# A two-layer graph network on one core: the order of the last two runs, and where four tiles of x lie

## The chip, the core and the metric

The kernel runs on one NeuronCore of one Trainium2 chip. TensorE (PE in the profile) multiplies matrices; VectorE (DVE), ScalarE (ACT) and GpSimd (POOL) do the elementwise work; SyncE (SP) issues all DMAs. Each engine takes its own instructions strictly in the order in which the program lists them and meets the others through semaphores, so a wait also holds whatever is listed behind it. The metric is the time of one execution in microseconds (us), as the median of several. Engines' busy times say little here by themselves; what counts is which wait ends last.

## The reference

There are 16 batches `x[b]` of 1024 nodes by 512 features and one 0/1 matrix `adj` (1024x1024). Two layers, each added to its input:

```python
h = relu(layernorm(x)); g = h @ W
e = leaky_relu(s1[:, None] + s2[None, :]) * adj      # s1, s2: g times the halves of a
x = x + elu(softmax(e) @ g + beta * g)               # layer 0
h = relu(layernorm(x))
x = x + (adj @ h) @ weight + bias                    # layer 1
```

The products must keep about float32 accuracy, so each operand is split into two float16 parts, "hi" and "lo", and a product is three matmuls (hi·hi, hi·lo, lo·hi), or two where `adj` is exact in float16.

## The kernel before

A batch is 8 tiles of 128 rows. Each passes through three stages, and iteration r of the program works on stage 0 of batch r, stage 1 of batch r-1 and stage 2 of batch r-2. Iterations 4 to 15 are a loop; 0 to 3 and the last two, r = 16 (stage 1 of batch 15, stage 2 of batch 14) and r = 17 (stage 2 of batch 15), are written out. Within an iteration the order on each engine is written by hand: every kind of step has a list of slots for its 8 tiles (`Times`), and each engine walks through the slots. A slot is no time, it only orders; the iteration has 1121 of them.

TensorE has four kinds of groups, each of 8 tiles in two halves of four, and each half uses the four PSUM banks `sums[0..3]`:

- `ATT` (L1009, operands PT and h): h times the attention rows, 24 matmuls a tile.
- `GW` (L1009, operands gT and w): that times W, "W's product", 12 matmuls a tile. It waits for `gT_lo_ready` of its whole half.
- `Y` (L1015, L1021): adjacency times the second layer's h, 16 matmuls a tile. The first half of batch 15's `Y` is split: 32 matmuls over tiles 0 to 3 of h ("early", after `h1_lo` of tiles 0 to 3), then the rest ("late", after `h1_lo` of all 8).
- `OUT` (L1009, operands yT and w): times the second weight, 12 matmuls a tile.

In r = 16 the order on TensorE is ATT 15 (rest of half 0), Y 14, OUT 14 half 0, GW 15 half 0, ATT 15 half 1, OUT 14 half 1, GW 15 half 1; in r = 17 it is Y 15 and OUT 15. Before it fills a bank, a group waits until the group before it in that order has had this bank emptied (`bank_free`; `blocks` is that order): ATT's by gT_lo, GW's by the elu, Y's by yT_lo, OUT's by RESULT.

The other engines carry each product on:

- after ATT: `GT_HI` (ACT, L709) and `GT_LO` (DVE, L885) split the result.
- after GW: `ELU_EXP` (ACT, L714), `ELU` (DVE, L890, L892), `ADD_X` (POOL, L639: x1 = x + elu), `STATS1` (DVE, L940, L942), and once per half `RSTD1` (POOL, L625, L628) and `SHIFT1` (DVE, L833); then per tile `RELU1` (ACT, L756), `H1_HI` (ACT, L752), `H1_LO` (POOL, L646). `h1` has two buffers, so RELU1 of tile n waits for H1_LO of tile n-2. RELU1 and all behind it in a half needs the statistics of its four tiles.
- after Y: `YT_HI` (ACT, L719), `YT_LO` (DVE, L897). After OUT: `RESULT` (DVE, L903), which also needs `ADD_BIAS` (POOL, L652), and `STORE` (SP, L565).

The x of a batch is loaded twice. Stage 0 reads it into `x_in`, four buffers for eight tiles (tile n in buffer n % 4). `RELOAD_X` (SP, L568) brings it again into `x1[:, n]`, once the result of the batch before has been stored from there (`stored[n]`). `TURN` (SP, L580) is the DMA transpose of the attention rows into PT, behind `ROWS_LO` (DVE, L908).

Of the kernel before, what the change touches and what calls it, by code (L numbers as in the profile page):

```python
# [8 lines left out]
ALU = mybir.AluOpType  # L9
# [22 lines left out]
class Times:  # L32
# [5 lines left out]
    def __init__(self, times, *at_start):  # L38
        self.times, self.at_start = times, at_start

    def of(self, b):
        if isinstance(b.number, int) and b.number < len(self.at_start):
            at_start = [time - SLOTS * b.number for time in self.at_start[b.number]]
            return at_start + self.times[len(at_start):]
        return self.times
# [101 lines left out]
              [2857])  # L147
# [31 lines left out]
                 [2889, 2893, 2953, 2983, 3277, 3307, 3387, 3391])  # L179
# [13 lines left out]
              [3121, 3472])  # L193
# [3 lines left out]
               [3150, 3482])  # L197
# [3 lines left out]
              [3153, 3271, 3308, 3386, 3485, 3499])  # L201
# [3 lines left out]
              [3223, 3315, 3320, 3403, 3494])  # L205
# [3 lines left out]
              [3230, 3334, 3400, 3457])  # L209
# [97 lines left out]
def two_layers(nc, x, adj, W, a, beta, weight, bias, out):  # L307
# [23 lines left out]
    with ExitStack() as ctx:  # L331
# [203 lines left out]
        def _(sp):  # L535
            def tile_of(tensor, b, n):
                return tensor[bass.ds(b.number, 1), n * P:(n + 1) * P, :].rearrange("o p c -> (o p) c")
# [75 lines left out]
        def _(pool):  # L613
# [57 lines left out]
        def _(act):  # L671
# [29 lines left out]
            def step(b, time):  # L701
# [83 lines left out]
        def _(dve):  # L785
# [90 lines left out]
            def step(b, time):  # L876
# [286 lines left out]
```

## Times and profile before

| | us |
|---|---|
| median of 3 runs | 1869.58 |
| lowest and highest | 1868.17, 1872.12 |
| the profiled execution, its own time | 1869.94 |
| its span, first to last instruction | 1868.1 |
| PE busy in the span | 1800.2 (96%) |
| DVE, ACT, POOL busy | 1447.8, 1049.4, 793.4 |
| chain that ended last: share of PE | 88% |

All positions below are microseconds from the start of the span. A matmul's row shows 0.38 us, but they are pipelined: in a dense run each starts 0.216 us after the one before it (56.99 us for 264). The last iteration but one, r = 16, begins on TensorE at about 1706; its OUT 14 half 1 begins at 1785.4, and the program ends at 1868.1.

### The profile page before, as it was taken

How to read it: one execution, taken by the hardware profiler on the slowest of the kernel's cores; microseconds unless marked ns; L12 is line 12 of the kernel's file. 1: busy time of each engine (PE TensorE's matmuls, PEld its weight loads, DVE VectorE, ACT ScalarE, POOL GpSimd, SP SyncE). 2: the span in 40 equal slices, each digit the busy share in tenths (PEclk: the TensorE clock that was granted, in tenths of full speed). 3: DMA queues.
4: the chain of work that ended last, by engine and by line, in shares of the span. 5: the costliest groups of instructions: out<-in, count | busy, mean ns of one | idle time of the engine just before them, and what ended most of it. 6: DMA issues, size and time to landing. Idle time of an engine off the chain costs nothing.

```text
span 1868.1 us, 26221 instructions
## 1 busy us (share of the span) xinstructions
PE 1800.2 (96%) x8331; PEld 821.6 (44%) x8331; DVE 1447.8 (78%) x2461; ACT 1049.4 (56%) x1600; POOL 793.4 (42%) x648
## 2 busy tenths in 40 slices
PE   3887999999999999999999999999999999999989
PEld 1333444444444444444444444444444444444434
DVE  7998988887877878887787878778887788886332
ACT  4877665655646456565656556555564646645231
POOL 2255254543525434353543525444353543536141
PEclk9998999999999999999999999999999999999989
DMA  6987954646354462654546365453744456264211
GB/s 197 220 173 171 225 126 113 158 100 167 107 144 130 123 181 66 162 147 105 155 119 165 91 147 147 118 165 84 161 129 126 136 136 171 67 153 118 68 45 46
DMA packets 380211, 250.38 MB, mean 134 GB/s; under 512 B 313104, under 2 KB 313104, under 8 KB 380048
## 3 DMA queue, kind: packets, MB, share of 16 engines
q1 hardware_dynamic: 380048, 248.32, 52.6%
q8 instruction: 88, 1.44, 0.3%
q14 instruction: 75, 0.61, 0.1%
HBM read 139.20 MB, written 33.55 MB: 92 GB/s over the span
## 4 chain that ended last, share of the span: by engine, by line
PE 88%; SPq 3%; DVE 2%; POOL 1%; issue 1%; DMA 1%; ACT 0%; DVEq 0%; ACTq 0%; POOLq 0%
PE sums L1009 63%; PE sums L1015 12%; PE sums L1021 12%; SPq L559 1%; SPq L580 1%; SPq L589 1%; PE s_rows L979 1%; DMA PT<-rows_lo 1%; POOL x L639 0%; DVE elu L890 0%; DVE stats_of L961 0%; POOL h_lo L646 0%; DVE rows_lo L908 0%; DVE elu L892 0%; DMA x_in<-in_x_dram 0%
## 5 line engine op out<-in xcount | busy, mean ns | idle before, releaser
L1009 PE MATMUL sums<-PT,h_hi 128*128 128x512 f16 x1792 | 533.0, 379 | 0.4 <-DMA PT<-rows_lo 0.4
L1009 PE MATMUL sums<-PT,h_lo 128*128 128x512 f16 x896 | 339.6, 379 | 0.0
L658 POOL TENSOR_TENSOR h_lo<-h,h_hi 128x512 f16<-128x512 f32 x128 | 167.1, 1306 | 398.1 <-ACT h_hi L767 398.1
L639 POOL TENSOR_TENSOR x<-x,elu 128x512 f32<-128x512 f32 x128 | 171.2, 1342 | 368.4 <-DVE elu L892 195.9
L1009 PEld LDWEIGHTS sums<-PT,h_hi 128*128 128x128 f16 x1792 | 175.0, 98 | 212.6 <-issue 1.3
L1015 PE MATMUL sums<-adjT_hi,h_hi 128*128 128x512 f16 x1024 | 245.8, 382 | 18.0 <-POOL h_lo L646 17.2
L1021 PE MATMUL sums<-adjT_hi,h_lo 128*128 128x512 f16 x1024 | 244.9, 381 | 0.0
L646 POOL TENSOR_TENSOR h_lo<-h,h_hi 128x512 f16<-128x512 f32 x128 | 169.4, 1326 | 119.0 <-ACT h_hi L752 119.0
L1009 PE MATMUL sums<-w_hi,yT_hi 128*128 128x512 f16 x512 | 194.0, 379 | 0.0
L1009 PE MATMUL sums<-w_lo,yT_hi 128*128 128x512 f16 x512 | 194.0, 379 | 0.0
L1009 PE MATMUL sums<-w_hi,yT_lo 128*128 128x512 f16 x512 | 194.0, 379 | 0.0
L908 DVE SCALAR_TENSOR_TENSOR rows_lo<-probs,scale,rows_hi 128x1024 f16<-128x1024 f32 x120 | 157.6, 1314 | 35.1 <-ACT rows_hi L727 28.8
L756 ACT ACTIVATE h<-x,shift,rstd 128x512 f32<-128x512 f32 x128 | 103.1, 807 | 144.2 <-DVE shift L833 123.1
L714 ACT ACTIVATE elu<-sums,z_rows 128x512 f32<-128x512 f32 x128 | 87.4, 685 | 154.5 <-PE sums L1009 150.6
L652 POOL TENSOR_TENSOR x<-x,bias_rows 128x512 f32<-128x512 f32 x128 | 173.8, 1371 | 0.0
L1009 PE MATMUL sums<-w_hi,gT_hi 128*128 128x512 f16 x448 | 169.8, 379 | 0.0
L1009 PE MATMUL sums<-w_lo,gT_hi 128*128 128x512 f16 x448 | 169.8, 379 | 0.0
L1009 PE MATMUL sums<-w_hi,gT_lo 128*128 128x512 f16 x448 | 169.8, 379 | 0.0
L929 DVE SCALAR_TENSOR_TENSOR probs<-s_rows,s,probs 128x1024 f32<-128x1024 f32 x120 | 153.4, 1278 | 14.2 <-ACT probs L743 12.8
L772 ACT ACTIVATE h<-x_in,shift,rstd 128x512 f32<-128x512 f32 x120 | 95.7, 807 | 121.6 <-DVE s L954 61.8
L1015 PEld LDWEIGHTS sums<-adjT_hi,h_hi 128*128 128x128 f16 x1024 | 100.4, 98 | 136.8 <-POOL h_lo L646 17.9
L1021 PEld LDWEIGHTS sums<-adjT_hi,h_lo 128*128 128x128 f16 x1024 | 100.7, 98 | 122.5 <-issue 2.9
(126 smaller groups left out, 2894.9 us busy)
## 6 DMA issues: line engine op xcount, KB each, us to landing
adj_in<-in_adj_dram SPq DMA_DIRECT2D x128, 512.0 KB, 3.9
x<-in_x_dram SPq DMA_DIRECT2D x128, 256.0 KB, 3.2
out_dram<-x SPq DMA_DIRECT2D x128, 256.0 KB, 2.4
x_in<-in_x_dram SPq DMA_DIRECT2D x120, 256.0 KB, 3.4
h_hi<-in_adj_dram SPq DMA_DIRECT2D x4, 512.0 KB, 4.9
PT<-rows_hi SPq DMA_TRANSPOSE x128, 3.5
PT<-rows_lo SPq DMA_TRANSPOSE x128, 3.3
h_lo<-in_adj_dram SPq DMA_DIRECT2D x4, 512.0 KB, 5.5
```

Of the source, the lines that this page charges most:

```text
L639: pool.tensor_tensor(x1[:, n, :], x1[:, n, :], elu[:, n % 2, :], ALU.add).then_inc(x1_ready, 1)
L646: pool.tensor_tensor(h1_lo[:, n, :], h1[:, n % 2, :], h1_hi[:, n, :], ALU.subtract)\
L652: pool.tensor_tensor(x1[:, n, :], x1[:, n, :], bias_rows[:, :], ALU.add).then_inc(x1_bias_ready, 1)
L658: pool.tensor_tensor(h0_lo[:, b.parity, n, :], h0_of(b, n), h0_hi[:, b.parity, n, :], ALU.subtract)\
L714: act.activation(elu[:, n % 2, :], sums[n % 4][:, :], ACT.Exp, scale=z_rows[:, b.parity, n:n + 1])\
L756: act.activation(h1[:, n % 2, :], x1[:, n, :], ACT.Relu, bias=shift1[:, n:n + 1], scale=rstd1[:, n:n + 1]).then_inc(h1_ready, 1)
L772: act.activation(h0_of(b, n), x1[:, n, :] if b.first else x_in[:, n % 4, :], ACT.Relu, bias=shift0[:, n:n + 1], scale=rstd0[:, n:n + 1]).t ...
L908: dve.scalar_tensor_tensor(rows_lo[:, n % 2, :], probs_of(b, n), p_scale, rows_hi[:, n % 2, :], ALU.mult, ALU.subtract).then_inc(rows_lo_r ...
L929: dve.scalar_tensor_tensor(own, s2_rows[b.parity][:, :], s1[:, b.parity, n:n + 1], own, ALU.add, ALU.max)\
L1009: last = pe.matmul(bank, stationary, moving, start=(j == 0), stop=(j == len(pairs) - 1))
L1015: pe.matmul(sums[d][:, :], h1_hi[:, j, cols], adjT_hi[:, j, rows], start=(start and j == tiles[0]), stop=False)
L1021: last = pe.matmul(sums[d][:, :], h1_lo[:, j, cols], adjT_hi[:, j, rows], start=False, stop=(stop and j == tiles[-1]))
```

## The change

Each `Times` gets a further argument, `at_end`: slots for batches 14 and 15 in the last two iterations, counted from the start of r = 16 (slots of the loop stay). All engines get new orders there. On TensorE r = 16 becomes: ATT 15 (rest of half 0), Y 14, OUT 14 half 0, GW 15 half 0, ATT 15 half 1, **GW 15 half 1, OUT 14 half 1**, then Y 15 and OUT 15. `bank_free` follows it: OUT 14 half 1 waits for the elu of GW 15 half 1, and Y 15 for RESULT of OUT 14 half 1.

For tiles 4 to 7 of batch 15 the second load of x is dropped. Their x is what layer 0 read into `x_in`, and ADD_X, STATS1, RELU1, ADD_BIAS, RESULT and STORE work on it there; ADD_X then waits for `h0_ready` in place of `x_reloaded`.

```diff
+        if isinstance(b.number, int) and b.number >= BATCHES - 2:
+            left = self.at_end[b.number - BATCHES + 2]
+            return self.times[:len(self.times) - len(left)] + [time + SLOTS * (BATCHES - b.number) for time in left]
...
 ROWS_LO:  +  at_end=([], [0, 8, 21, 27])
 TURN:     +  at_end=([], [0, 3, 27, 61])
 ATT:      +  at_end=([], [0, 1, 193, 245, 297, 349])
 GT_HI:    +  at_end=([], [0, 9, 10, 248, 300, 351, 403])
 GT_LO:    +  at_end=([], [1, 5, 6, 11, 289, 312, 359, 411])
 GW:       +  at_end=([], [89, 115, 141, 167, 419, 445, 471, 497])
 ELU_EXP:  +  at_end=([], [118, 144, 254, 259, 448, 474, 500, 526])
 ELU:      +  at_end=([], [126, 159, 261, 279, 456, 481, 507, 533])
 ADD_X:    +  at_end=([], [137, 170, 273, 291, 478, 493, 519, 545])
 STATS1:   +  at_end=([], [151, 271, 296, 304, 517, 543, 551, 559])
 RSTD1:    +  at_end=([], [314, 568])
 SHIFT1:   +  at_end=([], [324, 578])
 RELU1:    +  at_end=([3, 5], [326, 357, 384, 414, 581, 588, 614, 641])
 H1_HI:    +  at_end=([2, 4, 7], [364, 391, 409, 423, 595, 621, 647, 653])
 H1_LO:    +  at_end=([0, 1, 3, 4], [371, 398, 416, 441, 602, 628, 654, 666])
 ADD_BIAS: +  at_end=([2, 5, 6, 7, 8, 9, 10], [428, 452, 465, 577, 678, 690, 703, 716])
 Y:        +  at_end=([2, 3, 4, 5, 6, 7, 8, 9], [710, 727, 744, 761, 779, 813, 848, 883])
 OUT:      +  at_end=([10, 12, 37, 63, 523, 549, 575, 601], [917, 943, 969, 995, 1021, 1047, 1073, 1099])
 RESULT:   +  at_end=([23, 40, 66, 92, 580, 587, 604, 630], [946, 972, 998, 1024, 1049, 1075, 1101, 1127])
 STORE:    +  at_end=([22, 57, 87, 100, 588, 595, 612, 638], [954, 980, 1006, 1032, 1058, 1084, 1110, 1136])
...
+        def x1_of(b, n):
+            return x_in[:, n % 4, :] if b.last and n >= TH else x1[:, n, :]
...
                 for n in tiles_at([] if b.first else RELOAD_X.of(b), time):
+                    if b.last and n >= TH:
+                        continue
...
-                    pool.wait_ge(x_reloaded[n], b.count(16, 16))
-                    pool.tensor_tensor(x1[:, n, :], x1[:, n, :], elu[:, n % 2, :], ALU.add).then_inc(x1_ready, 1)
+                    if b.last and n >= TH:
+                        pool.wait_ge(h0_ready, b.count(T, n + 1))
+                    else:
+                        pool.wait_ge(x_reloaded[n], b.count(16, 16))
+                    pool.tensor_tensor(x1_of(b, n), x1_of(b, n), elu[:, n % 2, :], ALU.add).then_inc(x1_ready, 1)
```

The lists above are joined to their names for reading; LOAD_ADJ, SCORES, LEAKY, MASK, EXP, DIAGONAL, ROWS_HI, RECIP, YT_HI, YT_LO and RELOAD_X have such lists too, and the other uses of `x1[:, n, :]` named above become `x1_of(b, n)`.

## Rows read from the trace of the kernel before

**Rows 1.** Waits of PE, from 1640 us to the end: us in total, times, longest.

```profile
PE sums L1015 <- POOL h_lo L646: 7.4, 1, 7.4
```

**Rows 2.** The chain that ended last, from 1600 us: start us, us, what.

```profile
1744.17 56.99 PE sums L1009 x264
...
1864.87 0.75 DVE x L903
```

**Rows 3.** Timeline of PE around its wait: start us, us, instructions [idle before].

```profile
1805.95 0.38 PE L1009 MATMUL sums<-w_hi,gT_lo 128*128 128x512 f16 x1
1813.71 1.89 PE L1015 MATMUL sums<-adjT_hi,h_hi 128*128 128x512 f16 x4 [7.38 <-POOL h_lo L646]
...
1823.22 1.03 PE L1015 MATMUL sums<-adjT_hi,h_hi 128*128 128x512 f16 x4
```

**Rows 4.** Windows: busy (x instructions) of PE, PEld, DVE, ACT, POOL; granted clock, DMA, GB/s.

```profile
1816.00:1819.00 3.00, 3.00 (x9) 1.06 (x7) 0.00 (x0) 2.93 (x5) 2.51 (x3) 0.50 0.00 0
1819.00:1820.00 1.00, 1.00 (x7) 0.40 (x5) 0.00 (x0) 0.35 (x1) 0.79 (x2) 1.00 0.03 8
```

**Rows 5.** Timeline of PE: the first matmul of OUT 14 half 1.

```profile
1785.44 0.38 PE L1009 MATMUL sums<-w_hi,yT_hi 128*128 128x512 f16 x1
```

**Rows 6.** Timeline of ACT in the last 90 us.

```profile
1780.47 0.69 ACT L709 ACTIVATE gT_hi<-sums,scale 128x512 f16<-128x512 f32 x1 [4.49 <-PE sums L1009]
1785.65 0.69 ACT L709 ACTIVATE gT_hi<-sums,scale 128x512 f16<-128x512 f32 x1 [4.49 <-PE sums L1009]
1789.09 1.52 ACT L756 ACTIVATE h<-x,shift,rstd 128x512 f32<-128x512 f32 x2 [2.76 <-DVE shift L833]
...
1792.46 0.81 ACT L756 ACTIVATE h<-x,shift,rstd 128x512 f32<-128x512 f32 x1 [1.33 <-POOL h_lo L646]
1793.18 0.61 ACT L752 ACTIVATE h_hi<-h 128x512 f16<-128x512 f32 x1
1798.60 0.69 ACT L714 ACTIVATE elu<-sums,z_rows 128x512 f32<-128x512 f32 x1 [4.80 <-PE sums L1009]
...
1806.37 0.69 ACT L714 ACTIVATE elu<-sums,z_rows 128x512 f32<-128x512 f32 x1
```

**Rows 7.** Timeline of DVE, the same stretch.

```profile
1781.19 0.75 DVE L885 SCALAR_TENSOR_TENSOR gT_lo<-sums,scale,gT_hi 128x512 f16<-128x512 f32 x1 [2.68 <-ACT gT_hi L709]
1788.24 0.75 DVE L903 SCALAR_TENSOR_TENSOR x<-sums,o_scales,x 128x512 f32<-128x512 f32 x1 [6.30 <-PE sums L1009]
1788.90 0.15 DVE L833 SCALAR_TENSOR_TENSOR shift<-mean,rstd 128x4 f32<-128x4 f32 x1
...
1810.10 0.69 DVE L940 BATCH_NORM_STATS2 stats_of<-x 128x6 f32<-128x512 f32 x1 [0.24 <-POOL x L639]
1810.89 0.18 DVE L942 BATCH_NORM_AGGREGATE mean<-stats_of 128x2 f32<-128x6 f32 x1
1812.57 1.11 DVE L833 SCALAR_TENSOR_TENSOR shift<-mean,rstd 128x4 f32<-128x4 f32 x1 [1.49 <-POOL rstd L628]
```

**Rows 8.** Timeline of POOL, the same stretch.

```profile
1791.21 1.16 POOL L646 TENSOR_TENSOR h_lo<-h,h_hi 128x512 f16<-128x512 f32 x1 [10.01 <-ACT h_hi L752]
1793.87 1.16 POOL L646 TENSOR_TENSOR h_lo<-h,h_hi 128x512 f16<-128x512 f32 x1 [1.51 <-ACT h_hi L752]
1800.61 1.26 POOL L639 TENSOR_TENSOR x<-x,elu 128x512 f32<-128x512 f32 x1 [5.58 <-DVE elu L892]
...
1811.51 1.02 POOL L628 TENSOR_TENSOR rstd<-var,minus_half 128x4 f32<-128x4 f32 x1
1812.50 1.15 POOL L646 TENSOR_TENSOR h_lo<-h,h_hi 128x512 f16<-128x512 f32 x1
```

**Rows 9.** Timeline of SP's queue, the last turn of batch 15's attention rows.

```profile
1754.05 1.33 SPq L580 DMA_TRANSPOSE PT<-rows_lo  x1
```

**Rows 10.** Timeline of PE near the start: the matmul after an idle of 2.10 us.

```profile
55.72 0.38 PE L1009 MATMUL sums<-w_hi,PT 128*128 128x512 f16 x1 [2.10 <-DMA PT<-h_lo]
```

**Rows 11.** Timeline of PE near the start: the matmul after an idle of 2.26 us.

```profile
119.39 0.61 PE L1009 MATMUL sums<-w_hi,PT 128*128 128x512 f16 x1 [2.26 <-DVE elu L892]
```

More of the change, by code:

```diff
@@ L32, with __init__ @@
 class Times:
-    def __init__(self, times, *at_start):
-        self.times, self.at_start = times, at_start
+    def __init__(self, times, *at_start, at_end=([], [])):
+        self.times, self.at_start, self.at_end = times, at_start, at_end
     def of(self, b):
@@ L146 @@
               [1919],
-              [2857])
+              [2857],
+              at_end=([], [22]))
 ATT = Times([1048, 1100, 1152, 1204, 1756, 1807, 1859, 1911],
@@ L178 @@
                  [1755, 1872, 1955, 2002, 2019, 2032, 2141, 2145],
-                 [2889, 2893, 2953, 2983, 3277, 3307, 3387, 3391])
+                 [2889, 2893, 2953, 2983, 3277, 3307, 3387, 3391],
+                 at_end=([], [53, 91, 113, 126, 958, 1036, 1062, 1088]))
 ADD_X = Times([1676, 1685, 1687, 1716, 2005, 2013, 2051, 2074],
@@ L192 @@
               [2188, 2366],
-              [3121, 3472])
+              [3121, 3472],
+              at_end=([], [314, 568]))
 SHIFT1 = Times([1972, 2231],
@@ L196 @@
                [2219, 2385],
-               [3150, 3482])
+               [3150, 3482],
+               at_end=([], [324, 578]))
 RELU1 = Times([1973, 2002, 2013, 2123, 2199, 2223, 2260, 2266],
@@ L200 @@
               [2222, 2242, 2297, 2326, 2387, 2394, 2428, 2442],
-              [3153, 3271, 3308, 3386, 3485, 3499])
+              [3153, 3271, 3308, 3386, 3485, 3499],
+              at_end=([3, 5], [326, 357, 384, 414, 581, 588, 614, 641]))
 H1_HI = Times([2003, 2032, 2086, 2154, 2213, 2248, 2262, 2285],
@@ L204 @@
               [2231, 2251, 2306, 2346, 2407, 2423, 2437, 2451],
-              [3223, 3315, 3320, 3403, 3494])
+              [3223, 3315, 3320, 3403, 3494],
+              at_end=([2, 4, 7], [364, 391, 409, 423, 595, 621, 647, 653]))
 H1_LO = Times([1826, 1942, 2029, 2200, 2262, 2315, 2361, 2453],
@@ L208 @@
               [2268, 2313, 2325, 2353, 2414, 2430, 2444, 2458],
-              [3230, 3334, 3400, 3457])
+              [3230, 3334, 3400, 3457],
+              at_end=([0, 1, 3, 4], [371, 398, 416, 441, 602, 628, 654, 666]))
 ADD_BIAS = Times([2037, 2522, 2590, 2604, 2680, 2682, 2764, 2885],
@@ L212 @@
                  [2375, 2616, 2773, 2878, 2907, 2994, 3255, 3280],
-                 [3308])
+                 [3308],
+                 at_end=([2, 5, 6, 7, 8, 9, 10], [428, 452, 465, 577, 678, 690, 703, 716]))
 Y = Times([2376, 2411, 2448, 2484, 2519, 2553, 2588, 2627],
           [1431, 1448, 1465, 1483, 1500, 1534, 1573, 1608],
-          [2486, 2521, 2556, 2590, 2627, 2662, 2696, 2731])
+          [2486, 2521, 2556, 2590, 2627, 2662, 2696, 2731],
+          at_end=([2, 3, 4, 5, 6, 7, 8, 9], [710, 727, 744, 761, 779, 813, 848, 883]))
 YT_HI = Times([2428, 2463, 2527, 2627, 2631, 2648, 2663, 2665],
               [1469, 1485, 1507, 1517, 1537, 1601, 1634, 1645],
-              [2524, 2558, 2593, 2628, 2664, 2699, 2733, 2788])
+              [2524, 2558, 2593, 2628, 2664, 2699, 2733, 2788],
+              at_end=([12, 15, 16, 18, 19, 21, 22, 23], [729, 747, 764, 781, 816, 850, 885, 920]))
 YT_LO = Times([2476, 2485, 2536, 2615, 2620, 2637, 2639, 2647],
               [1476, 1526, 1541, 1547, 1596, 1608, 1663, 1693],
-              [2530, 2590, 2641, 2648, 2681, 2706, 2772, 2805])
+              [2530, 2590, 2641, 2648, 2681, 2706, 2772, 2805],
+              at_end=([10, 14, 16, 17, 18, 19, 20, 24], [736, 753, 771, 788, 823, 857, 952, 978]))
 OUT = Times([2661, 2687, 2714, 2741, 3084, 3109, 3135, 3161],
             [1643, 1671, 1699, 1725, 1751, 1777, 1805, 1831],
-            [2768, 2794, 2822, 2848, 3196, 3222, 3248, 3274])
+            [2768, 2794, 2822, 2848, 3196, 3222, 3248, 3274],
+            at_end=([10, 12, 37, 63, 523, 549, 575, 601], [917, 943, 969, 995, 1021, 1047, 1073, 1099]))
 RESULT = Times([2640, 2695, 2710, 2750, 3083, 3113, 3149, 3157],
                [1699, 1707, 1761, 1780, 1805, 1897, 1934, 1987],
-               [2811, 2850, 2878, 2920, 3225, 3261, 3296, 3333])
+               [2811, 2850, 2878, 2920, 3225, 3261, 3296, 3333],
+               at_end=([23, 40, 66, 92, 580, 587, 604, 630], [946, 972, 998, 1024, 1049, 1075, 1101, 1127]))
 STORE = Times([2562, 2661, 2741, 2832, 2986, 3094, 3107, 3161],
               [1707, 1829, 1868, 1959, 1993, 1998, 2006, 2023],
-              [2819, 2859, 2927, 2957, 3233, 3269, 3361, 3365])
+              [2819, 2859, 2927, 2957, 3233, 3269, 3361, 3365],
+              at_end=([22, 57, 87, 100, 588, 595, 612, 638], [954, 980, 1006, 1032, 1058, 1084, 1110, 1136]))
 LOAD_A = [12]
@@ L755, in step @@
                     at_least(act, h1_lo_ready, b.count(T, n + 1 - 2))
-                    act.activation(h1[:, n % 2, :], x1[:, n, :], ACT.Relu, bias=shift1[:, n:n + 1],
+                    act.activation(h1[:, n % 2, :], x1_of(b, n), ACT.Relu, bias=shift1[:, n:n + 1],
                                    scale=rstd1[:, n:n + 1]).then_inc(h1_ready, 1)
```

25 lines of the change are left out of this document (21 added, 4 removed), and 34 rows, old and new, of tables (ADD_X, ATT, DIAGONAL, ELU).

## The prediction, made before the kernel was run

> **What bounds the kernel now.** I read the times, then the busy shares, then PE's waits, then the timelines of the engines around the one wait that is left. TensorE is 96% busy and is on 88% of the chain that ended last, so a change of order can only win where PE stands still. From 1640 us to the end PE waits once, 7.4 us, for the subtraction that makes h_lo [rows 1]. The edit touches nothing before about 1706, and all of PE's other waits lie in the first 155 us. So the question is this one wait and what stands in its place.
>
> The wait lies between the two last iterations. The last matmul of GW 15 half 1 starts at 1805.95; dense spacing is 56.99 / 264 = 0.216 us [rows 2], so the next could start at 1806.17, but the first of Y 15 starts at 1813.71 [rows 3]: 7.54 us lost. It has a second part that no wait shows. After the idle time the granted clock is 0.50, the 1.2 GHz level, up to 1819, and 1.00 (2.4 GHz) behind it [rows 4]. The 32 early matmuls of Y 15 run from 1813.71 to 1823.22 [rows 3]: 9.51 us where 32 x 0.216 = 6.91 would do. That is 2.60 us more. Together the boundary costs 10.14 us.
>
> Why does PE wait there? Everything from GW's end to h1_lo is a chain through four engines, and in front of Y 15 there is nothing else to multiply. Even the early matmuls, which need tiles 0 to 3 alone, wait, because in the hand-written order H1_LO of tile 3 stands behind RSTD1 of half 1: the row of h_lo at 1812.50 follows the rstd at 1811.51 [rows 8].
>
> **What the change removes.** OUT 14 half 1 is 48 matmuls, 48 x 0.216 = 10.36 us, and now lies between GW 15 half 1 and Y 15. I check both halves of Y 15's need against it. Let S be the start of the last ELU_EXP of GW 15 half 1; the last GW matmul starts 0.42 before it (1805.95 against 1806.37 in the trace; the same distance before and after). Then OUT 14 half 1 starts at S - 0.21, early Y can start at S + 10.15 and late Y at S + 10.15 + 6.91 = S + 17.06.
>
> Early Y: H1_LO of tiles 0 to 3 now stands ahead of the ADD_X of half 1 on POOL. By the walk below tile 3 is ready some 7 us before S. It also needs banks: RESULT of tile 4 follows SHIFT1 in DVE's list, at S + 7.3, before S + 10.15; RESULT of tile 7 at about S + 11.1 is wanted at S + 15.3. No wait.
>
> Late Y: the chain of half 1. ELU_EXP to ADD_X takes 1800.61 - 1798.60 = 2.01 and the addition 1.26 [rows 6, 8]. DVE has the statistics of tiles 5 and 6 to do after the last elu, at some 0.89 each, so those of tile 7 start at about S + 3.64. They take 1810.10 to 1811.07 = 0.97 [rows 7]: S + 4.61. Then var, rstd and the shift: 1811.07 to 1812.53 is 1.46 to rstd's end [rows 8]; the shift starts 0.04 later, but lasts 1.11 and ends with the POOL instruction that started beside it (1812.50 + 1.15). Now ADD_BIAS of tile 3 stands there, 1.26 by the like addition. So RELU1 starts at S + 4.61 + 2.75 = S + 7.36. The new list has two RELU1 first and then one H1_HI, RELU1, H1_HI in turn. The trace has this pattern in half 0: RELU1 x2 at 1789.09, H1_HI 1790.52, H1_LO 1791.21, RELU1 1792.46 [rows 6, 8], then H1_HI 1793.18 and H1_LO 1793.87 to 1795.03. Carried on to four tiles, with each RELU1 waiting for the H1_LO two tiles back, the last H1_LO ends 9.7 after the first RELU1: S + 17.06. Late Y wants it at S + 17.06. I charge 0.1 us for the semaphore; bounds 0 and 1.5, as such a chain can slip by one instruction of POOL.
>
> The shift beside the addition is one place for the Trainium skill. The rows: 0.15 us for this shift where POOL is idle, 1.11 where a POOL instruction starts 0.07 us ahead of it [rows 7, 8]. "SBUF — State Buffer" (Who interferes with whom) says that a DVE instruction with two SBUF inputs and a GpSimd instruction that reads SBUF share a port, and the second to start is held for all of the first. The trace agrees. Without the hold the chain would end about 1.1 us earlier and the 0.1 would be 0, the rest of the sum unchanged.
>
> **What it adds.** GW 15 half 1 now stands directly behind ATT 15 half 1 and needs its last tile split. PE could go on at 1785.44 [rows 5]. GT_HI of tile 7 starts at 1785.65, as the trace has it [rows 6]; GT_LO starts 1781.19 - 1780.47 = 0.72 behind GT_HI and takes 0.75 [rows 6, 7]; 0.06 to PE (h_lo ends at 1813.65, PE starts at 1813.71). GW starts at 1785.65 + 0.72 + 0.75 + 0.06 = 1787.18: a new wait of 1.74 us. In the kernel before OUT 14 half 1 lay over it.
>
> Does the clock fall in it? An idle of 2.10 us left matmuls starting 0.21 us apart [rows 10], one of 2.26 us left them 0.41 us apart [rows 11]; both come after other gaps. This one is shorter than both and comes after 80 us without a gap, so I take 0. If it falls, I price it by the fall seen at 1813.71: 2.60 us.
>
> GT_HI of tile 7 is no longer alone on ACT: RELU1 of tiles 0 to 2 and H1_HI of tiles 0 and 1 stand ahead of it. I walked them. ELU_EXP of tiles 2 and 3 now stand behind GT_HI 4 (ends 1770.8), their elus end at 1772.7 and 1774.7, the last statistics at 1777.1, rstd at 1778.6; the shift finds POOL idle (0.15); RELU1 0 from 1778.8; GT_HI 6 1780.47 to 1781.16; RELU1 1, H1_HI 0, H1_LO 0 to 1783.65; RELU1 2, H1_HI 1 to 1785.1. GT_HI 7 can start at 1785.65 with 0.55 us to spare. Bounds of this cost: 0, and whatever the chain slips beyond 0.55.
>
> Edits that I price at nothing, with their cover. The second load of tiles 4 to 7 fed additions that waited for the elu, not the load [rows 8]; it has to go, because their stores now come after ADD_X. Steps of r = 16 in front of slot 89 are packed and reordered behind 48 us of PE work. Three can reach PE. H1_LO 7 of batch 14 ends at about 1714.6 by the new lists; Y 14 wants it at 1716.4. GT_LO 3 moves behind the first YT_LO to about 1724.1; Y 14's fourth tile wants its bank at 1726.8. The turn of rows 7 moves behind STORE 14.1 and RELOAD_X 15.0 on SP, which block it for a transfer each; before it was issued at 1754.05 [rows 9], behind as many, and now at 1753 to 1754; the 3.3 us to landing end near 1757.5, and ATT 15 half 1 begins 96 matmuls before 1785.44, at 1764.7. YT_LO 6 and 7 of batch 15 now stand behind one RESULT each, but their banks are wanted about 1 us later still. Loads and stores of SP keep their place behind what they wait for. The end, one RESULT (1864.87, 0.75 us [rows 2]) and a store, is the same.
>
> **Sum.** -7.54 - 2.60 + 1.74 + 0.10 = -8.30 us. The profiled execution took 1869.94 in all, so 1861.64; it lies 0.36 above the median of the three runs, so 1861.3 for the median.
>
> **Rivals.** (a) *The clock falls in the new wait*: the first dozen matmuls of GW 15 half 1 at half speed, +2.6: 1863.9. For it: 2.26 us was enough once. Against: 2.10 was not. Chance 0.13.
> (b) *The late chain or a packed queue slips*: ACT, DVE and POOL now hand over to each other with no slack in front of late Y, and 2 to 3 us in front of Y 14's banks. Each slip is one instruction (1.1 to 1.4 us) or two, with PE idle and perhaps a clock step: 1862.5 to 1866. For it: my two ends meet at S + 17.06. Against: a slip of tens of ns costs as much. Chance 0.14.
> (c) *Nothing gained, or slower: GT_HI 7 behind the half-0 chain.* In the trace SHIFT1 stood behind RESULT of OUT 14's first tile, and RELU1 0 came at 1789.09 [rows 6, 7]. If half 0's statistics were as late as that again, GT_HI 7 would come 6.3 us after it, at 1795.4, PE would wait 9.8 us more and the clock would fall (2.6): 1861.3 + 12.4 = 1873.7. It decides from 0.55 us of slip, and cancels the gain from about 6.3 us of slip on if the clock falls with it. Against: in the new lists SHIFT1 waits for nothing of batch 14. Chance 0.03, and 0.03 more for something between that ends within 0.2%.
> (d) *The change doesn't do what it says*: the lists leave PE's order as it was, or Y 15 keeps waiting as before: 1869.6, or worse by the 1.7. The slots say otherwise. Chance 0.02.
>
> **How the numbers follow.** Forecast 0.65; the rivals 0.13, 0.14, 0.06, 0.02. The floor is the sum without new waits, 1869.58 - 10.14 = 1859.4; runs differ by about 1 us to either side. Range 1859.6 to 1865.0, which takes in (a) and the nearer half of (b). A measurement of this kernel can tell 0.2%, 3.7 us, from no change: faster means below 1865.8, which holds for the forecast, (a) and nearly all of (b): 0.91; same 0.06; slower 0.03.
>
> **What would show it.** In PE's waits of the new kernel: a wait of GW for gT_lo of 1.6 to 1.8 us at about 1786; no wait, or under 1 us, of Y for h_lo behind 1805; granted clock 1.00 throughout the last 80 us; early Y in 6.9 us. RELU1 2 on ACT ends before ATT 15's last tile does. PE's last matmul about 8.3 us earlier, the tail behind it unchanged. The forecast is wrong if the clock reads 0.50 behind the new wait, if Y 14 or ATT 15 half 1 wait for a bank or a DMA, or if late Y waits for more than an instruction of POOL.

## The result and the profile after

| | before | changed |
|---|---|---|
| median, us | 1869.42 (6 runs) | 1863.70 (6 runs) |
| lowest and highest | 1868.17, 1872.12 | 1862.03, 1864.37 |
| the profiled execution | 1869.94 | 1864.37 |
| its span | 1868.1 | 1862.5 |

The ratio of the times is 0.9965, with an interval of 0.9954 to 0.9976: faster by 0.35%, 5.7 us where 8.3 were forecast. The time lies in the range; the gain is smaller than the sum. In a second series, on another occasion, the same kernel had a median of 1861.44 beside 1870.65 for the kernel before, ratio 0.9954 (0.9942 to 0.9966), and this is 9.2 us. So the first thing to find out was which part of these numbers belongs to the edit.

PE's waits in the changed kernel from 1640 us to the end, as answer to [rows 1] (us in total, times, longest; lines have moved by 45, so L1054 is the old L1009, L1060 the old L1015):

```profile
PE sums L1054 <- DVE gT_lo L930: 1.7, 1, 1.7
PE sums L1060 <- POOL h_lo L691: 0.3, 1, 0.3
```

The one wait of 7.4 us has become one of 1.7 in another place and one of 0.3 in the old place. The timeline of PE around both, as answer to [rows 3] and [rows 5]:

```profile
1787.56 0.38 PE L1054 MATMUL sums<-PT,h_lo 128*128 128x512 f16 x1
1789.59 0.38 PE L1054 MATMUL sums<-w_hi,gT_hi 128*128 128x512 f16 x1 [1.66 <-DVE gT_lo L930]
...
1810.31 1.03 PE L1060 MATMUL sums<-adjT_hi,h_hi 128*128 128x512 f16 x4
...
1817.63 1.04 PE L1060 MATMUL sums<-adjT_hi,h_hi 128*128 128x512 f16 x4 [0.25 <-POOL h_lo L691]
```

The next matmul behind 1787.56 could have started at 1787.78, so the new wait costs 1.81 us. Early Y starts at 1810.31 right behind OUT 14, without a wait, and its 32 matmuls could end at 1810.31 + 6.91 = 1817.22; late Y starts at 1817.63, 0.41 later. The windows (busy of PE, PEld, DVE, ACT, POOL; granted clock, DMA share, GB/s), as answer to [rows 4], show full clock behind both:

```profile
1789.00:1792.00 3.00, 2.41 (x12) 1.14 (x13) 0.45 (x1) 1.51 (x3) 2.74 (x3) 1.00 0.00 0
...
1806.00:1816.00 10.00, 10.00 (x48) 4.58 (x47) 3.96 (x5) 5.22 (x8) 4.82 (x5) 1.00 0.28 106
1816.00:1822.00 6.00, 5.75 (x28) 2.43 (x27) 0.77 (x2) 1.19 (x2) 6.00 (x6) 1.00 0.01 3
```

**Splitting the time at a step that the change doesn't touch.** The last RSTD1 of batch 14 runs on POOL just before the new lists take effect. First the kernel before, then the changed one (timeline of POOL: start us, us):

```profile
1702.03 1.02 POOL L628 TENSOR_TENSOR rstd<-var,minus_half 128x4 f32<-128x4 f32 x1
```

```profile
1704.36 1.02 POOL L669 TENSOR_TENSOR rstd<-var,minus_half 128x4 f32<-128x4 f32 x1
```

Up to this step, in code that is the same in both, the changed execution has lost 2.33 us. From here to the last RESULT, shown for the changed kernel, it takes less:

```profile
1859.28 0.75 DVE L948 SCALAR_TENSOR_TENSOR x_in<-sums,o_scales,x_in 128x512 f32<-128x512 f32 x1 [1.84 <-PE sums L1054]
```

1859.28 - 1704.36 = 154.92 us, where [rows 2] gives 1864.87 - 1702.03 = 162.84. The edit is worth 7.92 us in this pair of profiles, against 8.30 in the sum; 2.33 were lost elsewhere, and 7.92 - 2.33 is the 5.6 by which the spans differ. I call the two parts *head* (start of the span to this rstd) and *tail* (from there to the last RESULT), and every experiment is read by both.

### The profile page after: what moved, and what is told of

Same layout as the page of the kernel before. It is cut to its first block, busy times and chain, and to the rows that moved or that the text cites. A ratio compares the mean times of both kernels' runs of the same rounds, so it can differ in the third digit from the quotient of the medians.

```text
span 1862.5 us, 26217 instructions
## 1 busy us (share of the span) xinstructions
PE 1797.4 (97%) x8331; PEld 820.0 (44%) x8331; DVE 1451.8 (78%) x2461; ACT 1048.5 (56%) x1600; POOL 791.2 (42%) x648
## 4 chain that ended last, share of the span: by engine, by line
PE 83%; DVE 5%; issue 3%; ACT 2%; POOL 2%; SPq 2%; DMA 1%; DVEq 0%; POOLq 0%; ACTq 0%
PE sums L1054 60%; PE sums L1060 11%; PE sums L1066 11%; DVE stats_of L1006 1%; SPq L621 1%; POOL h_lo L691 1%; SPq L598 1%; PE s_rows L1024 1%; POOL x L684 1%; DVE elu L935 1%; POOL x L697 0%; DVE gT_lo L930 0%; DVE shift L878 0%; DVE probs L974 0%; DVE rows_lo L953 0%
## 5 line engine op out<-in xcount | busy, mean ns | idle before, releaser
L1054 PE MATMUL sums<-PT,h_hi 128*128 128x512 f16 x1792 | 533.0, 379 | 0.2
L1054 PE MATMUL sums<-PT,h_lo 128*128 128x512 f16 x896 | 339.6, 379 | 0.0
L684 POOL TENSOR_TENSOR x<-x,elu 128x512 f32<-128x512 f32 x124 | 164.6, 1331 | 364.5 <-DVE elu L937 190.6
L1054 PEld LDWEIGHTS sums<-PT,h_hi 128*128 128x128 f16 x1792 | 174.8, 98 | 212.7 <-issue 2.0
L1060 PE MATMUL sums<-adjT_hi,h_hi 128*128 128x512 f16 x1024 | 244.1, 380 | 13.3 <-POOL h_lo L691 10.9
L1054 PE MATMUL sums<-w_hi,yT_hi 128*128 128x512 f16 x512 | 194.0, 379 | 0.0
L1054 PE MATMUL sums<-w_lo,yT_hi 128*128 128x512 f16 x512 | 194.0, 379 | 0.0
L1054 PE MATMUL sums<-w_hi,yT_lo 128*128 128x512 f16 x512 | 194.0, 379 | 0.0
L1054 PE MATMUL sums<-w_hi,gT_hi 128*128 128x512 f16 x448 | 169.8, 379 | 1.7 <-DVE gT_lo L930 1.7
L1054 PE MATMUL sums<-w_hi,gT_lo 128*128 128x512 f16 x448 | 169.8, 379 | 0.0
L1054 PE MATMUL sums<-w_lo,gT_hi 128*128 128x512 f16 x448 | 169.8, 379 | 0.0
L1060 PEld LDWEIGHTS sums<-adjT_hi,h_hi 128*128 128x128 f16 x1024 | 99.9, 98 | 131.9 <-POOL h_lo L691 11.6
```

The lines of the kernel that those rows point to most:

```text
L684: pool.tensor_tensor(x1_of(b, n), x1_of(b, n), elu[:, n % 2, :], ALU.add).then_inc(x1_ready, 1)
L1054: last = pe.matmul(bank, stationary, moving, start=(j == 0), stop=(j == len(pairs) - 1))
L1060: pe.matmul(sums[d][:, :], h1_hi[:, j, cols], adjT_hi[:, j, rows], start=(start and j == tiles[0]), stop=False)
```

## The experiments

Heads and tails, us, with the medians; the kernels of each series ran on one chip beside the kernel before. "Short waits" are PE's waits for gT_lo in Y between 300 us and the step that splits head and tail, times and total. In the head after_again, split_wait, bias_later and gt_hi_late have the code of the changed kernel, before_again and h_lo_3_sooner that of the kernel before.

| kernel | median | ratio to before, interval | head | tail | short waits |
|---|---|---|---|---|---|
| before | 1869.42 | | 1702.03 | 162.84 | 1, 0.8 |
| changed | 1863.70 | 0.9965 (0.9954 to 0.9976) | 1704.36 | 154.92 | 4, 2.3 |
| after_again | 1861.44 | 0.9954 (0.9942 to 0.9966) | 1703.68 | 154.94 | 3, 2.3 |
| split_wait | 1860.28 | 0.9948 (0.9935 to 0.9961) | 1702.19 | 153.92 | 2, 1.5 |
| bias_later | 1861.86 | 0.9956 (0.9944 to 0.9969) | 1705.09 | 154.51 | 1, 0.7 |
| gt_lo_sooner | 1860.03 | 0.9951 (0.9938 to 0.9964) | 1699.48 | 154.94 | 0 |
| before_again | 1868.81 | 0.9994 (0.9985 to 1.0003) | 1702.02 | 161.71 | 1, 0.7 |
| x_kept_alone | 1870.11 | 1.0001 (0.9991 to 1.0010) | 1700.95 | 163.06 | 2, 1.3 |
| h_lo_3_sooner | 1869.42 | 1.0003 (0.9994 to 1.0012) | 1701.54 | 163.04 | 1, 0.8 |
| gt_hi_late | 1864.69 | 0.9979 (0.9970 to 0.9988) | 1701.35 | 158.27 | 1, 0.6 |
| all_three | 1859.38 | 0.9935 (0.9921 to 0.9948) | 1701.89 | 152.88 | 0 |
| gt_lo_sooner_before | 1868.41 | 0.9988 (0.9979 to 0.9997) | 1701.99 | 162.12 | 0 |

### Is the loss in front of the edit a property of the changed program?

No edit in either: the same two kernels again.

> The changed kernel once more, for a second profile and more times. Where the profile of the kernel before and that of the changed one are laid side by side by the rstd steps of POOL, the changed one is 0.15 to 0.3 us ahead up to 586 us, and 2.33 us behind from 1490 us to 1704 us, before any instruction that the change moved. Theory A (chance): the 2.3 us are stalls of PE behind the passes of the loop, up to 0.85 us each, that fall differently in every execution; this profile then shows another number of them, and the rstd step near 1704 us lies anywhere from 1700 to 1706. Theory B (a property of the changed program): it lies at 1704.4 again, within 0.5, and the median of the kernel is then 8 us of gain less 2 us. In both, the wait of GW for gT_lo is 1.7 us again and late Y waits 0.3 to 0.5 us.

> The kernel before once more, for a second profile. Theory A (chance) expects the rstd step near 1702 us anywhere from 1700 to 1706, with another number of short stalls behind the loop's passes; theory B (a property of each program) expects it at 1702.0 within 0.5. The boundary of the last two iterations costs 10.1 us again: 7.4 us of wait for h_lo and 16 matmuls at the slow level.

The tail of the changed kernel came out the same within 0.02 us. The head lies anywhere from 1699.5 to 1705.1 in the twelve profiles (from 1701.0 to 1705.1 in the nine that leave the loop as it was); the two profiles of the kernel before happen to agree within 0.01. Theory B wanted 1704.4 within 0.5 from the changed program and got 1703.68; gt_hi_late, which has the same program up to this step, has 1701.35, and bias_later 1705.09. A loss of 2 us in every execution is rejected; the ratio of this series, 6.4 to 10.8 us of gain, leaves out the 6 us of theory B too. A smaller mean loss isn't excluded: of the five profiles with the new order and the old loop, four have a later head than every profile of the old order.

before_again brought a surprise in its tail: 161.71 against 162.84. PE waited the same 7.38 us, but the clock came back sooner. Its PE timeline:

```profile
1815.38 1.70 PE L1021 MATMUL sums<-adjT_hi,h_lo 128*128 128x512 f16 x4
1816.91 1.03 PE L1015 MATMUL sums<-adjT_hi,h_hi 128*128 128x512 f16 x4
...
1822.09 1.03 PE L1015 MATMUL sums<-adjT_hi,h_hi 128*128 128x512 f16 x4
```

Four matmuls take the dense 1.03 us from 1816.91 on; in the kernel before they do so only behind 1819. Early Y ran from 1813.70 to 1822.09, 8.39 us instead of 9.51: the low clock cost 1.48 us here and 2.60 there. In x_kept_alone it was 2.83, in gt_lo_sooner_before 1.88 (9.74 and 8.79 us less 6.91), each behind the same 7.38 us of idle. This term of the loss is not a number but a spread, and the gain of the edit has the same spread.

### x kept alone

The changed kernel with every `at_end` list taken out, so with the old order on all engines:

```diff
-                 [2823, 2897, 3030, 3102, 3273, 3369],
-                 at_end=([], [1, 2]))
+                 [2823, 2897, 3030, 3102, 3273, 3369])
...
-        if isinstance(b.number, int) and b.number >= BATCHES - 2:
+        if False:
```

> Changed kernel without the new lists: the order of the kernel before on all engines, but tiles 4 to 7 of batch 15 stay in x_in and are not loaded again. Theory of the prediction (the second load is off the path, its additions wait for the elu): nothing, within 0.2 us from the rstd step near 1702 us to the end, and PE waits 7.4 us for h_lo as before. Rival (the loads take part of the time that the change wins): 1 us or more of gain and a shorter wait.

```profile
PE sums L1029 <- POOL h_lo L660: 7.4, 1, 7.4
```

The wait for h_lo is 7.4 us as before, the tail 163.06 and the ratio 1.0001. The 0.22 us against the kernel before is the clock term just told (2.83 - 2.60 = 0.23). Keeping x brings nothing by itself. It only makes the swap possible, as those tiles' stores now lie behind ADD_X.

### Early Y freed from POOL's order, without the swap

An edit of the kernel before: H1_LO 3 goes ahead of ADD_X 6, and ADD_BIAS 0 behind RSTD1 of half 1.

```diff
+LAST_H1_LO = [1826, 1942, 2029, 2036, 2262, 2315, 2361, 2453]
+LAST_ADD_BIAS = [2190, 2522, 2590, 2604, 2680, 2682, 2764, 2885]
-                for n in tiles_at(H1_LO.of(b), time):
+                for n in tiles_at(LAST_H1_LO if b.last else H1_LO.of(b), time):
-                for n in tiles_at(ADD_BIAS.of(b), time):
+                for n in tiles_at(LAST_ADD_BIAS if b.last else ADD_BIAS.of(b), time):
```

> Kernel before, with H1_LO of batch 15's tile 3 moved ahead of ADD_X 6 on POOL and ADD_BIAS 0 moved behind RSTD1 of half 1, so that early Y is not held by the half-1 chain. The products stay in the old order. Early Y should start near 1807.7 instead of 1813.7 and take 6.9 us. Theory (only work that covers the chain helps; late Y needs tiles 4 to 7): PE then waits about 6 us for h_lo of tile 7, to about 1820.7, the granted clock falls in that wait, and late Y pays the 2.6 us that early Y paid: in all 0 to 0.5 us of gain. Rival (half the loss was POOL's order and can be had without the swap): late Y starts at 1820.7 at full clock, 2.6 us of gain, or more if the chain itself is shorter.

The timeline of PE:

```profile
1807.14 1.04 PE L1017 MATMUL sums<-adjT_hi,h_hi 128*128 128x512 f16 x4 [1.30 <-POOL h_lo L648]
...
1820.40 1.89 PE L1017 MATMUL sums<-adjT_hi,h_hi 128*128 128x512 f16 x4 [6.18 <-POOL h_lo L648]
```

Early Y starts some 6 us sooner, and PE then waits 6.18 us for tile 7, in front of late Y; the first four matmuls behind it take 1.89 us, the slow level. Tail 163.04, ratio 1.0003. The wait moved and kept its price. The order on POOL was what early Y waited for, but not what the boundary cost: late Y needs the chain of half 1 to its end, and with nothing else to multiply PE waits for that instead.

### The new wait removed

```diff
+                    ahead = 3 * (K - 1) if b.last and n == TH else 0
+                    if ahead:
+                        pe.wait_ge(gT_lo_ready, b.count(T, T - 1))
+                        for j, (stationary, moving) in enumerate(terms[:ahead]):
+                            pe.matmul(sums[n % 4][:, :], stationary, moving, start=(j == 0), stop=False)
                     pe.wait_ge(gT_lo_ready, b.count(T, TH * (n // TH + 1)))
```

> Changed kernel, but the first tile of GW 15 half 1 issues its 9 matmuls of the first three gT parts before it waits for the fourth: 9 x 0.216 = 1.94 us lie over the wait of 1.74. Theory of the prediction (the new wait is a plain term of the sum, nothing else holds PE there): no wait of GW for gT_lo above 0.1 us, and PE's last matmul 1.7 us earlier relative to the rstd step near 1704 us. Rival (the chain behind GW sets the end, not PE's count): the last ELU_EXP of GW comes 1.7 us earlier but late Y waits as much longer for h_lo.

PE has no wait for gT_lo there any more, but the tail fell by 1.02 us only (154.94 to 153.92). The rest came back as the rival said, in front of late Y, with 0.8 us of it. PE, then ACT, then POOL:

```profile
1812.36 1.03 PE L1066 MATMUL sums<-adjT_hi,h_lo 128*128 128x512 f16 x4
1814.45 1.04 PE L1060 MATMUL sums<-adjT_hi,h_hi 128*128 128x512 f16 x4 [1.06 <-POOL h_lo L691]
```

```profile
1794.74 0.69 ACT L759 ACTIVATE elu<-sums,z_rows 128x512 f32<-128x512 f32 x1 [3.07 <-POOL x_in L684]
1796.16 0.69 ACT L759 ACTIVATE elu<-sums,z_rows 128x512 f32<-128x512 f32 x1 [0.73 <-PE sums L1123]
```

```profile
1790.73 2.67 POOL L697 TENSOR_TENSOR x<-x,bias_rows 128x512 f32<-128x512 f32 x2
1793.37 2.49 POOL L684 TENSOR_TENSOR x_in<-x_in,elu 128x512 f32<-128x512 f32 x2
```

Late Y could start at 1812.36 + 0.86 = 1813.22; it starts 1.23 later, 0.82 more than in the changed kernel. The additions of tiles 4 and 5 stand behind two ADD_BIAS on POOL, and the third ELU_EXP waits 3.07 us for an elu buffer that the first of them frees. DVE takes the elu of tile 7 behind that of tile 6:

```profile
1796.18 0.75 DVE L937 SCALAR_TENSOR_TENSOR elu<-sums,z_rows,elu 128x512 f32<-128x512 f32 x1
1796.85 0.68 DVE L985 BATCH_NORM_STATS2 stats_of<-x_in 128x6 f32<-128x512 f32 x1
...
1797.73 0.83 DVE L935 TENSOR_SCALAR elu<-elu 128x512 f32<-128x512 f32 x1
```

It starts 1797.73 - 1796.16 = 1.57 us behind its ELU_EXP, where the changed kernel has 1800.90 - 1800.15 = 0.75, and the difference is the 0.82. So POOL's queue, not PE, now carries the chain: a wait is worth only as much as the chain behind it can move up.

### The hold on the shift removed

```diff
-               at_end=([2, 5, 6, 7, 8, 9, 10], [428, 452, 465, 577, 678, 690, 703, 716]))
+               at_end=([2, 5, 6, 7, 8, 9, 10], [428, 452, 465, 605, 678, 690, 703, 716]))
```

> Changed kernel with one slot different: ADD_BIAS of batch 15's tile 3 stands behind H1_LO 4 on POOL instead of directly behind RSTD1 of half 1. Theory (the shift on DVE is held by the POOL instruction that starts beside it): the shift lasts 0.15 us instead of 1.23, RELU1 4 starts 1.1 us earlier behind the rstd, and the 0.4 us that late Y waits are gone: 0.4 us in all. Rival (the shift is slow for another reason, such as the semaphore or the small tile): it still lasts over 1 us and late Y waits 0.3 us or more. The time alone can't tell 0.4 us; the rows can.

DVE and POOL in the changed kernel, then DVE here:

```profile
1806.61 1.23 DVE L878 SCALAR_TENSOR_TENSOR shift<-mean,rstd 128x4 f32<-128x4 f32 x1 [1.49 <-POOL rstd L669]
```

```profile
1806.55 1.27 POOL L697 TENSOR_TENSOR x<-x,bias_rows 128x512 f32<-128x512 f32 x1
```

```profile
1807.35 0.16 DVE L878 SCALAR_TENSOR_TENSOR shift<-mean,rstd 128x4 f32<-128x4 f32 x1 [1.49 <-POOL rstd L669]
```

0.16 instead of 1.23 us, late Y without a wait, tail 154.51: 0.43 less than in after_again. The shift in the changed kernel ends with the addition beside it (1807.84 and 1807.82). One slot of another engine's queue decides it, and the rival (the semaphore or the small tile) falls. The median can't tell 0.4 us (1861.86 against 1861.44 in the same series); the tail can.

### The slip of GT_HI, and the clock

```diff
-               at_end=([], [0, 9, 10, 248, 300, 351, 403]))
+               at_end=([], [0, 9, 10, 248, 300, 351, 424]))
```

> Changed kernel with GT_HI of batch 15's tile 7 moved behind RELU1 3 and H1_HI 3 on ACT. It should start near 1790.0 instead of 1788.0, so that GW 15 half 1 waits 3.7 us instead of 1.7. Theory 1 (a slip of this queue reaches the end one for one, and the clock stays): PE's last matmul 2.0 us later relative to the rstd step near 1704 us. Theory 2 (the granted clock falls in a wait of 3.7 us): 2.0 + 2.6 = 4.6 us later, and GW's first dozen matmuls start 0.43 us apart. Rival 3 (there is slack behind GW): less than 1 us.

```profile
1788.66 0.55 PE L1054 MATMUL sums<-w_hi,gT_hi 128*128 128x512 f16 x1 [3.73 <-DVE gT_lo L930]
1789.01 0.63 PE L1054 MATMUL sums<-w_lo,gT_hi 128*128 128x512 f16 x1
...
1792.29 0.38 PE L1054 MATMUL sums<-w_hi,gT_hi 128*128 128x512 f16 x1
```

```profile
1788.60:1792.00 3.40, 3.33 (x9) 1.16 (x10) 0.00 (x0) 0.00 (x0) 2.87 (x3) 0.52 0.00 0
```

The wait grew by 3.73 - 1.66 = 2.07 us and the clock fell: at 0.52 granted the first nine matmuls take 1792.29 - 1788.66 = 3.63 us instead of 9 x 0.216 = 1.94, which is 1.69 us. Late Y's wait is gone, 0.41 back. 2.07 + 1.69 - 0.41 = 3.35; the tail grew by 158.27 - 154.92 = 3.35. The rival of the prediction in which GT_HI stands behind a slow chain is real at this price: 2 us of slip take 3.3 of the 8 us. Theory 2 was right on the fall and put its size (2.6) too high.

### The short waits behind the loop's passes

```diff
-GT_LO = Times([1146, 1207, 1240, 1254, 1730, 1805, 1958, 1985],
+GT_LO = Times([1146, 1207, 1208, 1254, 1730, 1805, 1958, 1985],
```

> Changed kernel with one slot of the loop different: GT_LO of tile 2 stands directly behind GT_LO 1 on DVE, ahead of LEAKY 6 and ROWS_LO 5. In the changed kernel's profile PE waits four times for 0.7 us for this GT_LO behind a pass of the loop; in that of the kernel before once. Theory: behind a loop pass DVE starts ROWS_LO 4 late enough to be held by a POOL instruction (2.15 us instead of 1.28), and GT_LO 2, queued behind, frees its bank too late. With GT_LO 2 ahead there are no such waits in any pass: Y waits for gT_lo 0 times after 300 us, and the time is 1 to 3 us below that of the changed kernel. Rival (the lost time lies in the loop's jump itself): the waits move to another group and the time stays.

> Kernel before with the one slot of the loop: GT_LO 2 directly behind GT_LO 1. Theory (the short waits behind the loop's passes belong to both kernels and have nothing to do with the change): no wait of Y for gT_lo in the profile, where two profiles of the kernel before show one each; the median 0.5 to 2 us below that of the kernel before, the distance from the rstd step near 1702 to the last RESULT 161.5 to 163.1 as in the four profiles of the old order. Rival (only the changed program has them): no difference.

Where a short wait arises, in the changed kernel behind the jump near 1037 us, DVE, POOL and the wait on PE:

```profile
1037.51 2.15 DVE L953 SCALAR_TENSOR_TENSOR rows_lo<-probs,scale,rows_hi 128x1024 f16<-128x1024 f32 x1 [0.92 <-issue]
...
1054.62 0.75 DVE L930 SCALAR_TENSOR_TENSOR gT_lo<-sums,scale,gT_hi 128x512 f16<-128x512 f32 x1
```

```profile
1037.42 1.16 POOL L691 TENSOR_TENSOR h_lo<-h,h_hi 128x512 f16<-128x512 f32 x1 [2.04 <-ACT h_hi L797]
```

```profile
1055.43 1.90 PE L1060 MATMUL sums<-adjT_hi,h_hi 128*128 128x512 f16 x8 [0.69 <-DVE gT_lo L930]
```

The same place in the kernel before, where there was no wait:

```profile
1037.58 1.28 DVE L908 SCALAR_TENSOR_TENSOR rows_lo<-probs,scale,rows_hi 128x1024 f16<-128x1024 f32 x1 [0.69 <-issue]
...
1053.82 0.75 DVE L885 SCALAR_TENSOR_TENSOR gT_lo<-sums,scale,gT_hi 128x512 f16<-128x512 f32 x1
```

```profile
1037.71 2.17 POOL L646 TENSOR_TENSOR h_lo<-h,h_hi 128x512 f16<-128x512 f32 x1 [2.04 <-ACT h_hi L752]
```

Both instructions read two tensors of SBUF. Where POOL's starts first (by 0.09 us), DVE's takes 2.15 us; where DVE's is first (by 0.13 us), it takes 1.28 and POOL's takes 2.17. "SBUF — State Buffer" of the Trainium skill (Who interferes with whom) says that the issue order decides who blocks; the rows agree. DVE's idle time ahead of it at the jump is 0.92 us in one and 0.69 in the other, and this small difference picks the winner. If DVE loses, GT_LO, further down in its queue, comes late (1054.62 against 1053.82), and with it the bank that Y wants.

A pass of the loop holds two iterations, some 223 us, and ends in a jump back to its first instruction. Between 300 us and the split this place comes five times in each profile, from about 591 us on, so 45 times in the nine profiles that leave the loop as it was. In 16 of them DVE's idle time put down to issue is 0.79 us or more and ROWS_LO takes 2.06 us or more, and each of these is followed 18 us later by one of the short waits, 0.47 to 0.79 us long. In the other 29 the idle time is at most 0.76 us, ROWS_LO takes 1.28 or 1.29, and no short wait follows. By the rows POOL's instruction starts ahead of DVE's or at most 0.04 us behind it in the 16, and 0.06 or more behind it in the 29.

With GT_LO 2 ahead of that queue there is no wait of Y for gT_lo in the three profiles with the edit, although ROWS_LO is slow in five of their 15 places; the nine without it have 16 between them. In the old order the edit alone gives 0.9988 (0.9979 to 0.9997), 2.4 us between the medians where at most 2 were expected. In the new order its median is 1.4 us below after_again, which six and five runs can't establish. The rival "only the changed program has them" falls: the edit works in the kernel before too, and both of its profiles had one.

The heads still differ by 2.5 us with the edit (1699.48, 1701.99, 1701.89), so these waits are not all of the spread. One more cut, at the rstd step near 330 us, parts the two sources. First the changed kernel, then all_three:

```profile
330.10 1.02 POOL L669 TENSOR_TENSOR rstd<-var,minus_half 128x4 f32<-128x4 f32 x1
```

```profile
331.31 1.02 POOL L669 TENSOR_TENSOR rstd<-var,minus_half 128x4 f32<-128x4 f32 x1
```

In front of this step the twelve profiles lie between 328.4 and 333.7, old and new order mixed; the cause of that is open. Behind it the way to the rstd step near 1702 takes 1370.6 to 1370.8 us in the three profiles with the edit, 1371.4 to 1371.8 in the five with one short wait, 1372.5 and 1372.6 in the two with two, 1373.8 in the one with three and 1374.3 in the one with four. A late step thus costs some 0.7 to 1.1 us, mostly more than its wait. The 2.33 us that the changed execution had lost in front of the edit are these steps: at 330 us it was 0.15 ahead of the kernel before (330.25), and it had four of them where that had one. Whether the new order has them more often is not shown: 11 of 25 places against 5 of 20.

### All three edits together

> The three edits together on the changed kernel: the split wait in GW 15 half 1, ADD_BIAS 3 behind H1_LO 4, and GT_LO 2 directly behind GT_LO 1 in the loop. Alone the first gave 1.0 us between the rstd step near 1702 us and the last RESULT (it took 1.8 us of wait away and late Y waited 0.8 us longer), the second 0.4. Theory (late Y's wait is the half-1 chain, which the held shift makes 1.1 us longer): together 1.0 + 1.1 = 2.1 us, the distance falls from 154.9 to 152.8, and late Y waits at most 0.15 us. Rival (the chain has another part that moves with it): 1.4 us, the sum of the two alone. In the loop no wait of Y for gT_lo, so the rstd step near 1702 lies at or below 1702.

The three diffs are those above. Tail 152.88 (152.8 expected), late Y 0.17 us late (its last early matmuls, 1812.08 + 0.86 = 1812.94, against 1813.11):

```profile
1812.08 1.03 PE L1066 MATMUL sums<-adjT_hi,h_lo 128*128 128x512 f16 x4
1813.11 1.04 PE L1060 MATMUL sums<-adjT_hi,h_hi 128*128 128x512 f16 x4
```

The split wait gave 1.02 and the later bias 0.43 alone; together they gave 2.06, more than their sum. Alone the shorter shift could take away only the 0.41 that late Y waited; behind the split wait late Y waits 1.23, and the 1.07 of the shift come off in full. The elu of tile 7 still starts 1.57 us behind its ELU_EXP here (1797.45 against 1795.88). This is the fastest kernel of the study, 1859.38 us, ratio 0.9935 (0.9921 to 0.9948) to the kernel before. Against the changed kernel it was not timed in one series; the tails differ by 2.0 us.

## Why the prediction came out as it did

**What the edit removes**: the wait of 7.54 us and the low clock behind it are gone, as put. The 2.60 us of the clock was read from one execution. Other executions of the old order paid 1.48, 1.88 and 2.83, so the edit's worth is 6.8 to 8.2 us, by 7.54 - 1.81 - 0.41 plus this term. The sum took one reading as the price and the range had no term for its spread.

**The new wait**: 1.74 predicted, 1.81 measured. GT_HI 7 starts 0.62 us after ACT is free (0.55 predicted), so RELU1 and H1_HI ahead of it did not hold it:

```profile
1786.75 0.61 ACT L797 ACTIVATE h_hi<-h 128x512 f16<-128x512 f32 x1
1787.98 0.69 ACT L754 ACTIVATE gT_hi<-sums,scale 128x512 f16<-128x512 f32 x1 [0.62 <-PE sums L1054]
```

```profile
1788.70 0.75 DVE L930 SCALAR_TENSOR_TENSOR gT_lo<-sums,scale,gT_hi 128x512 f16<-128x512 f32 x1 [4.43 <-ACT gT_hi L754]
```

GT_LO ends at 1788.70 + 0.75 = 1789.45 and PE starts 0.14 later, where the semaphore was put at 0.06.

**The clock in the new wait** stayed, as chosen; the case of 2.6 us more did not happen in either profile of the changed kernel, nor in bias_later and gt_lo_sooner, which have the same wait. An idle of 3.73 us in the same place lowered it, and in h_lo_3_sooner one of 1.30 did not.

**Late Y's wait** was the mis-sized term: 0.10 predicted, 0.41 measured. The failing step is "DVE has the statistics of tiles 5 and 6 to do after the last elu, so those of tile 7 start at S + 3.64". S is 1800.15 here. POOL, then DVE:

```profile
1800.18 1.27 POOL L684 TENSOR_TENSOR x_in<-x_in,elu 128x512 f32<-128x512 f32 x1 [1.15 <-DVE elu L937]
```

```profile
1800.90 0.83 DVE L935 TENSOR_SCALAR elu<-elu 128x512 f32<-128x512 f32 x1
1801.77 0.75 DVE L937 SCALAR_TENSOR_TENSOR elu<-sums,z_rows,elu 128x512 f32<-128x512 f32 x1
...
1804.18 0.66 DVE L985 BATCH_NORM_STATS2 stats_of<-x_in 128x6 f32<-128x512 f32 x1
```

The same step in the kernel before, with POOL idle:

```profile
1804.50 0.43 DVE L890 TENSOR_SCALAR elu<-elu 128x512 f32<-128x512 f32 x1 [0.49 <-ACT elu L714]
```

The elu's first step took 0.83 us in place of 0.43, and the statistics of tile 7 started at S + 4.03. ADD_X ran on POOL until 1801.45, 0.55 us into the step. In the kernel before the step of tile 7 took 0.64 us, and an ADD_BIAS ran on POOL for its first 0.35. Both ended 0.28 or 0.29 us after POOL's instruction. So the rows point at the hold between the two engines, which the prediction had charged to the shift and not to the elu; no run took the ADD_X away to test it. From there on the chain is as long as predicted. H1_LO 7 ended at S + 17.43 where S + 17.06 was worked out.

**PE's other waits.** "All of PE's other waits lie in the first 155 us" was wrong. PE's waits in the kernel before from 155 to 1640 us:

```profile
PE sums L1015 <- DVE gT_lo L885: 0.8, 1, 0.8
PE sums L1009 <- DMA PT<-rows_lo: 0.4, 1, 0.4
```

The first is the short wait of the experiments, and the loop has it 0 to 4 times in an execution.

**Steps at no cost**: Y 14 and ATT 15 half 1 did not wait for a bank or a DMA. The last turn went out at 1755.68, which is 1753.35 without the 2.33 us of the head (1753 to 1754 predicted). Dropping the second load cost and brought nothing (x_kept_alone).

**The sum against the trace**: -7.54 - 2.60 + 1.81 + 0.41 = -7.92, which is the difference of the tails exactly. Of the 2.6 us between forecast and measured gain 0.4 are these two terms; the rest is in no step of the change. The prediction said "the edit touches nothing before about 1706" and then let one execution stand for everything before. Nine profiles with the loop as it was show that part moving by 4.1 us, and all twelve by 5.6. With medians of six executions against six and of six against eleven the gain came out once as 5.7 and once as 9.2, and the two intervals overlap. That the time fell in the range at 1863.70, 2.4 us above the forecast of 1861.3, says little about the terms; the tails do.

## What to carry to other kernels

Cut two profiles at a step that the edit can't reach, and compare the parts; a gain of 0.4 us that no median shows is then plain, and drift elsewhere stops passing for an effect. Work moved over a dependency chain uncovers the place it came from: price the latency there, and then ask how far the next chain can move up, since a wait is worth no more than that. Before a wait is worked at, ask what else the engine could multiply meanwhile; here freeing half of its inputs sooner only moved the wait. A step whose price varies from one execution to the next (here 1.5 to 2.8 us for the clock) belongs in the range.

## What the runs showed of the hardware that was not expected

- The same 7.38 us of idle in PE was followed by 3.2 us at the 1.2 GHz level in one execution of the kernel before (1813.70 to about 1816.9) and by over 5 in the other (1813.71 to 1819); four executions of the old order paid 1.48, 1.88, 2.60 and 2.83 us for it. The clock was still full behind idles of 1.30 and 1.66 us, and low behind 3.73 and 6.18.
- Behind a jump of the loop, DVE's idle time put down to issue lay between 0.66 and 0.99 us at the same place of the program. In the nine profiles that leave the loop as it was, behind 0.79 us or more the next instruction took 2.06 us or more in place of 1.28 beside POOL's, behind 0.76 or less it did not, and each slow one was followed 18 us later by a wait of PE of 0.47 to 0.79 us.
